# Splitting the output weights during self-attention and joining two blocks of a decoder layer

### What does this kernel compute?

```python
scores = jnp.einsum('bkgqd,bkmd->bkgqm', qg, k) / np.sqrt(HEAD_DIM)
scores = jnp.where(causal, scores, -jnp.inf)
attn = jax.nn.softmax(scores, axis=-1)
out = jnp.einsum('bkgqm,bkmd->bkgqd', attn, v)
...
x = _layernorm(x + out @ Wo)                     # self-attention, 4 x 512 rows of 1024
...
k_, v_ = jnp.split(kv @ Wkv + bkv, 2, axis=-1)   # the context product, 4 x 64 rows
```

### What was edited?

One block holds attention, projection and context product: each engine runs its attention part and goes straight on with its projection part, and semaphores of attention stand where the barrier stood. GpSimd splits the output weights, 256 of the 8192 columns in each group: the high part after the first normalisation of a step sequence, the rest after the second. The last group makes no next scores, exponentials or normalisations. GpSimd splits the projection's first 128 rows before the last merge. The context's inputs get tiles of their own in place of the used-up weights, and two chunks of its weights are loaded after the last projection tile.

```diff
+            WQ = KD * D // NG
+
+            def split_w_hi(n):
+                nc.gpsimd.tensor_tensor(cell_p[:, 0:1], c.ones[:], c.ones[:], ALU.mult)
+                at = bass.ds(n * WQ, WQ)
+                nc.gpsimd.tensor_tensor(w_part[0][:].rearrange("p k n -> p (k n)")[:, at], w_raw[:].rearrange("p k n -> p (k n)")[:, at],
+                                        c.ones[:].to_broadcast([P, WQ]), ALU.mult).then_inc(w_hi, 1)
+
+            def split_w_lo(n):
+                pool.wait_ge(w_hi, n + 1)
+                nc.gpsimd.tensor_tensor(cell_p[:, 1:2], c.ones[:], c.ones[:], ALU.mult)
+                at = bass.ds(n * WQ, WQ)
+                nc.gpsimd.tensor_tensor(w_part[1][:].rearrange("p k n -> p (k n)")[:, at], w_raw[:].rearrange("p k n -> p (k n)")[:, at],
+                                        w_part[0][:].rearrange("p k n -> p (k n)")[:, at], ALU.subtract).then_inc(w_split, 1)
+
+            def step(n, first=False, last=False, loading=False):
                 for j in range(GQ):
-                    normalise(n + (j + 2) // GQ, (j + 2) % GQ)
+                    if not last or j + 2 < GQ:
+                        normalise(n + (j + 2) // GQ, (j + 2) % GQ)
+                    if j == 0 and not first:
+                        pool.wait_ge(w_loaded, 16 * n if loading else 16 * KD)
+                        split_w_hi(n - 1)
+                    if j == 1 and not first:
+                        split_w_lo(n - 1)
                     if j == 2 and not first:
                         merge(n - 1)
...
+            step(NG - 1, last=True)
+            split_w_hi(NG - 1)
+            split_w_lo(NG - 1)
+            state["split_first"](pool)
             merge(NG - 1)
...
-            for k in range(KD):
-                nc.scalar.copy(w[0][:, k, :], w_raw[:, k, :]).then_inc(w_hi, 1)
...
-            for k in range(KD):
-                dve.wait_ge(w_hi, k + 1)
-                nc.vector.tensor_tensor(w[1][:, k, :], w_raw[:, k, :], w[0][:, k, :], ALU.subtract).then_inc(w_split, 1)
...
-            sp.wait_ge(ct_split, 1)
-            load_wkv(4)
-            sp.wait_ge(wkv_split, 1)
-            load_wkv(5)
             sp.wait_ge(o_split[1], 2 * B)
             load_wkv(6)
             load_wkv(7)
+            for s in range(2):
+                sp.wait_ge(summed[s], 2 * B + CR)
+            load_wkv(4)
+            load_wkv(5)
...
+        def project_tensor(pe):
+            pe.wait_ge(state["w_split"], NG)
+            pe.wait_ge(state["raised"], TPB * GQ * NG)
             with pe.Fori(0, B) as b:
```

More of the change, by code:

```diff
@@ L70, in project_qkv @@
         w = [sb(f"wqkv{n}", [P, KD, NKV * GW], F32R) for n in ("h", "l")]
+        x_high = sb("xTh", [P, 2, KD, L], F32R)
         w_raw = sb("w_raw", [P, 4, WH])
         x_raw = sb("x_raw", [P, 2, L])
-        x = [sb(f"xT{n}", [P, 2, KD, L], F32R) for n in ("h", "l")]
+        x = [x_high, sb("xTl", [P, 2, KD, L], F32R)]
         cs = sb("cs", [P, TPB, 2, HD])
@@ L395, in load_first_group, with attend @@
     load_v(sp, g, 0)
-def attend(nc, c, groups, attended, wo, w_raw, w_loaded):
+UNITS = 3
+def attend(nc, c, groups, attended, wo, w_raw, w_part, state):
     with ExitStack() as ctx:
@@ L410, in attend @@
         low, total, share = (sb(n, [P, GQ, TPB]) for n in ("low", "total", "share"))
-        UNITS, RING = 3, 4
+        RING = 4
         sc = ctx.enter_context(nc.psum_tensor("sc", [P, RING, BANK], F32))
@@ L420, in attend @@
         shifted = [sem(f"shifted{half}", 32) for half in range(2)]
-        block = ctx.enter_context(nc.Block())
+        w_loaded, w_hi, w_split = sem("w_loaded"), sem("w_hi"), sem("w_split")
+        cell_p = sb("cell2a", [P, 2])
+        state.update(scored=scored, raised=raised, mixed=mixed, out_copied=out_copied, merged=merged, w_split=w_split)
         TW = 3 * P
@@ L432, in staged, with attend_sync @@
             return v_pad[:, bass.ds(n % 2, 1), :, places, :].rearrange("p s k a d -> p (s k) a d")
-        @block.sync
-        def _(sp):
+        def attend_sync(sp):
             def shift(n, half, slot):
@@ L443, in step @@
                 for j in range(GQ):
-                    sp.wait_ge(scored, UNITS * (GQ * (g - 1) + j) + UNITS)
-                    load_q(sp, groups, j, q_group)
+                    if q_group is not None:
+                        sp.wait_ge(scored, UNITS * (GQ * (g - 1) + j) + UNITS)
+                        load_q(sp, groups, j, q_group)
                     if j == 0 and (not isinstance(g, int) or g > 2):
@@ L449, in step @@
                         shift(g - 2, 0, 1 - slot)
-                    if j == 3:
+                    if j == 3 and q_group is not None:
                         sp.wait_ge(v_staged, g)
@@ L455, in step @@
                 if wo_at is not None:
+                    if not isinstance(wo_at, int) or wo_at:
+                        sp.wait_ge(w_loaded, 16 * wo_at)
                     sp.dma_start(w_raw[:, bass.ds(wo_at, 1), :], wo[bass.ds(wo_at * P, P), :].rearrange("(k p) n -> p k n", p=P)).then_inc(w_loaded, 16)
@@ L466, in _ @@
                 step(2 * m + 2, 1, 2 * m + 2, 2 * m + 3)
-            step(NG - 1, 0, NG - 1, 0)
-            step(NG, 1, 0, None)
+            step(NG - 1, 0, NG - 1, None)
+            step(NG, 1, None, None)
             shift(NG - 2, 1, 0)
@@ L471, in _, with attend_tensor @@
             shift(NG - 1, 1, 1)
[L472 to L480, removed]
+        def attend_tensor(pe):
             def score(n, slot, lap, j, u, first=False):
@@ L525, in mix, with step, ahead @@
                     last.then_inc(mixed, 1)
-            def step(n, lap, parity):
+            def step(n, lap, parity, last=False):
                 for j in range(GQ):
-                    ahead = lambda u: score(n + 1, 1 - parity, lap + parity, j, u)
-                    turn_p(n + (j + 1) // GQ, (j + 1) % GQ, 0)
+                    def ahead(u):
+                        if not last:
+                            score(n + 1, 1 - parity, lap + parity, j, u)
+                    if not last or j < GQ - 1:
+                        turn_p(n + (j + 1) // GQ, (j + 1) % GQ, 0)
                     ahead(0)
-                    turn_p(n + (j + 1) // GQ, (j + 1) % GQ, 1)
+                    if not last or j < GQ - 1:
+                        turn_p(n + (j + 1) // GQ, (j + 1) % GQ, 1)
                     ahead(1)
@@ L543, in _, with attend_scalar @@
             pe.wait_ge(zeroed, 3)
-            with pe.Fori(0, NG // 2) as m:
+            with pe.Fori(0, NG // 2 - 1) as m:
                 step(2 * m, m, 0)
                 step(2 * m + 1, m, 1)
-        @block.scalar
-        def _(act):
+            step(NG - 2, NG // 2 - 1, 0)
+            step(NG - 1, NG // 2 - 1, 1, last=True)
+        def attend_scalar(act):
             def stage_v_hi(n, first=False):
@@ L570, in split_hi, with step, later, following @@
                 nc.scalar.copy(turned_to(0, j, part), turned_in(part)).then_inc(pT_hi, 1)
-            def step(n, first=False):
+            def step(n, first=False, last=False):
                 for j in range(GQ):
-                    later = lambda u: exponent(n + (j + 3) // GQ, (j + 3) % GQ, u)
-                    following = lambda part: split_hi(n + (j + 1) // GQ, (j + 1) % GQ, part)
+                    def later(u):
+                        if not last or j + 3 < GQ:
+                            exponent(n + (j + 3) // GQ, (j + 3) % GQ, u)
+                    def following(part):
+                        if not last or j + 1 < GQ:
+                            split_hi(n + (j + 1) // GQ, (j + 1) % GQ, part)
                     later(0)
@@ L584, in step @@
                     later(2)
-                    if j == 1:
+                    if j == 1 and not last:
                         stage_v_hi(n + 1, first=first)
@@ L595, in _, with attend_vector @@
             step(0, first=True)
-            with act.Fori(1, NG) as n:
+            with act.Fori(1, NG - 1) as n:
                 step(n)
+            step(NG - 1, last=True)
             copy_out(NG - 1, 1)
-        @block.vector
-        def _(dve):
+        def attend_vector(dve):
             def stage_v_lo(n):
@@ L628, in _ @@
                 split_lo(0, 0, part)
-            with dve.Fori(0, NG) as n:
+            with dve.Fori(0, NG - 1) as n:
                 for j in range(GQ):
@@ L638, in _, with attend_gpsimd @@
                     find_lowest(n + 1, j, 2)
-        @block.gpsimd
-        def _(pool):
+            for j in range(GQ - 1):
+                split_lo(NG - 1, j + 1, 0)
+                split_lo(NG - 1, j + 1, 1)
+                if j == 0:
+                    invert(NG - 1, GQ - 1)
+        def attend_gpsimd(pool):
             def normalise(n, j):
@@ L656, in merge @@
                 nc.gpsimd.tensor_tensor(rows, rows, others, ALU.add).then_inc(merged, 1)
-            def step(n, first=False):
-                for j in range(GQ):
-                    normalise(n + (j + 2) // GQ, (j + 2) % GQ)
```

(119 more changed lines are left out.)

### What does the profiler show before the change?

The page is one execution under the profiler, slowest core; times in us unless marked ns, Lnnn a source line. Parts: engine busy times, 40 slices in busy tenths (PEclk is TensorE's granted clock), DMA queues, the critical chain, the costliest instruction groups (busy, mean ns, idle before and its releaser), DMA issues. The chain is left out here.

```text
span 2288.1 us, 39531 instructions
## 1 busy us (share of the span) xinstructions
PE 2213.4 (97%) x12466; PEld 1889.0 (83%) x12466; DVE 1666.9 (73%) x2973; ACT 1102.9 (48%) x2453; POOL 974.3 (43%) x1106
## 2 busy tenths in 40 slices
PE   8999999999999799989999999989999999989997
PEld 7888788888888688978888888878888888879997
DVE  4765499999999644547777777777777777776665
ACT  4221299999999200353443433443344433444442
POOL 4554288888888666212222222212222222232221
PEclk9999999999999899999999999999999999999998
DMA  5444255444444263632122212263122212132111
GB/s 191 150 132 133 90 139 146 111 110 110 110 110 100 100 229 149 239 129 74 55 73 73 73 55 73 74 216 115 55 73 73 73 56 72 55 121 74 73 63 48
DMA packets 134041, 240.07 MB, mean 105 GB/s; under 512 B 50176, under 2 KB 59392, under 8 KB 133984
## 3 DMA queue, kind: packets, MB, share of 16 engines
q1 hardware_dynamic: 127648, 216.26, 30.4%
q10 hardware_dynamic: 6336, 23.07, 2.5%
HBM read 165.87 MB, written 52.43 MB: 95 GB/s over the span
## 5 line engine op out<-in xcount | busy, mean ns | idle before, releaser
L1348 DVE TENSOR_TENSOR acc<-o_ps,acc 128x512 f32<-128x512 f32 x504 | 337.7, 687 | 103.7 <-PE o_ps L1187 96.2
L646 POOL TENSOR_TENSOR probs<-probs,share 128x128 f32<-128x128 f32 (+3 forms) x520 | 360.2, 724 | 70.2 <-DVE share L615 70.2
L1422 POOL TENSOR_TENSOR xp<-xp,xshare 128x512 f32<-128x512 f32 x64 | 66.8, 1044 | 636.4 <-DVE xshare L1337 636.4
L1258 ACT CAST uh<-gu_ps 64x512 fp32r<-64x512 f32 x256 | 148.8, 581 | 305.2 <-PE gu_ps L1147 302.0
L565 ACT ACTIVATE probs<-sc,low 128x128 f32<-128x128 f32 (+3 forms) x524 | 292.3, 605 | 0.0
L1323 DVE TENSOR_TENSOR ul<-gu_ps,uh 64x512 fp32r<-64x512 f32 x256 | 176.3, 689 | 86.4 <-ACT uh L1258 84.6
L619 DVE TENSOR_TENSOR pTl<-tp,pTh 128x512 fp32r<-128x512 f32 (+1 forms) x258 | 210.2, 815 | 6.6 <-ACT pTh L570 1.1
L1157 PE MATMUL s_ps<-x1Th,gh 128*128 128x512 f32 x512 | 208.8, 408 | 1.5 <-DVE x1Tl L1354 0.8
L1415 POOL TENSOR_TENSOR xwol<-xwo_raw,xwoh 128x512 fp32r<-128x512 f32 x128 | 161.7, 1295 | 113.4 <-ACT xwoh L1252 113.4
L1187 PE MATMUL o_ps<-uh,xpTh 128*128 128x512 f32 x504 | 203.7, 404 | 2.3 <-DVE acc L1348 2.3
L1157 PE MATMUL s_ps<-x1Tl,gh 128*128 128x512 f32 x512 | 202.9, 396 | 0.0
(11 more groups left out here) (224 smaller groups left out, 5504.4 us busy)
## 6 DMA issues: line engine op xcount, KB each, us to landing
wq_raw<-in_wqT_dram SPq DMA_DIRECT2D x32, 1024.0 KB, 4.9
xwo_raw<-in_xa_wo_dram SPq DMA_DIRECT2D x32, 1024.0 KB, 4.8
qT<-qs SPq DMA_DIRECT2D x396, 64.0 KB, 1.8
x_raw<-in_xT_dram SPq DMA_DIRECT2D x32, 256.0 KB, 3.1
qs<-qk_hi SPq DMA_DIRECT2D x32, 256.0 KB, 2.0
qs<-qk_lo SPq DMA_DIRECT2D x32, 256.0 KB, 2.0
rest<-both SPq DMA_DIRECT2D x64, 128.0 KB, 2.2
attended<-both SPq DMA_DIRECT2D x64, 128.0 KB, 2.3
```

The lines of the kernel that those rows point to most:

```text
L646: nc.gpsimd.tensor_tensor(s, s, share[:, j, q:q + 1].to_broadcast([P, PW[q]]), ALU.mult).then_inc(shared, 1)
L1348: nc.vector.tensor_tensor(a, sum_bank(n, t, j), a, ALU.add).then_inc(added[j], 1)
```

### What were the times without the change?

| | |
|---|---|
| time, median of 3 | 2290.62 us (2290.35 to 2291.04) |
| the profiled execution: its time, its span | 2289.83 us, 2288.1 us |
| busy share of the span | PE 97%, DVE 73%, ACT 48%, POOL 43% |
| attention, 290 to 734 us (444.00 us): busy | PE 440.09, ACT 443.74, DVE 421.13, POOL 379.50 us |
| 748 to 766 us (18.00 us): busy | PE 4.84, DVE 12.07, ACT 9.91, POOL 12.44 us; granted TensorE clock 0.62 |
| 766 to 930 us (164.00 us): busy | PE 164.00 us; granted clock 1.00 |
| projection tiles in steady state | one every 10.88 us (rows' split starts at 829.26 and 840.14) |

### What was predicted before the run?

TensorE was taken to bound attention groups and projection tiles, other engines the stretch between. 2290.6 us less 13 at that stretch plus 6 in the groups gave 2284 us, 8 in 10 between 2275 and 2294.

### Faster or slower?

The changed kernel is slower by 2.6%.

What follows compares the result with a forecast made beforehand.

Steps and rivals of the forecast that it cites:

- The bound at the seam: Between attention and projection, engines other than TensorE set the time; at most 15.2 us can be won, 13 us expected.
- the last link: Between attention and projection, GpSimd's remaining work up to the first rows' split holds TensorE's start until near 749.5.
- the lowered clock: In the first projection tile, 1 us added to 10.9 us, so that the tile ends near 761.5.
- paced by the weight split: Before the change, the weight split set the first projection tile's pace; it ended near 774.7, 26.1 us after attention.
- The size of the parts: In each attention group, GpSimd's two 256-column weight parts take about 0.7 and 0.8 us, filling gaps of 0.60 and 0.73.
- the price of their overrun: In the attention groups, each weight part overruns by some 0.1 us: 0.2 us a group, 6 us in 31 groups.
- the merge's overrun: In attention groups, the normalisation after the merge begins at once; that step takes 3.97 us start to start, not 3.4.
- The way to the other side: GpSimd's parts cost 0.6 us a group, 19 us, ending near 2296 us; chance of slower by over 0.2%: 0.20.
- The barrier only moves: After the projection, the moved barrier and later loads of two context chunks, landing well before use, were given no cost.

### Why was the prediction wrong?

The prediction was 2284 us, a gain of 13 us at the seam between attention and projection less 6 us in the attention groups; the kernel took 2350.23 us, against 2290.83 us before.

**The main cause of the loss.** In 22 of 30 attention groups one VectorE instruction, the subtraction that makes the rest of the values, took 3.2 us instead of 0.36, because it had to wait until GpSimd had finished the four instructions of its next normalisation; such groups are 17.1 to 18.1 us long instead of 14.3, and the groups together took 69.0 us more. Without that instruction, and with all of GpSimd's new work in place, the kernel took 2282.9 us; with the second weight part moved behind the merge, the instruction took 0.36 us in every group and the kernel 2283.3 us; with only the two parts added to the kernel before, it took 2363.0 us.

**The bound at the seam held, one reading of it did not.** It was said that TensorE there waited for others, that 15.2 us could be won at most, and that GpSimd would become the last link, with TensorE starting near 749.5. Counted from the merge of group 29, it started 19.28 us after it, which is 749.45 on the scale of before, behind 3.55 us of waiting for GpSimd. The first tile then took 13.4 us where 11.9 were forecast, as the lowered clock cost 2.5 us instead of 1, so the gain was 11.8 us instead of 13. That the first tile before was "paced by the weight split" is not in the trace: TensorE waited for no weights within it, and its 13.0 us were long because it began at the lower clock (pairs of matmuls 0.85 us apart at first, 0.45 us later). Nor did the new place of the weight split bring the gain: with the block joined and the weights split at the projection's start, as before, the kernel took 2283.55 us and the seam was some 11 us shorter.

**The size of the parts held, the price of their overrun did not.** The two weight parts of a group were put at 0.7 and 0.8 us and took 0.72 and 0.84 us. The overrun was priced at 0.2 us a group, 6 us in all, and no run shows such a price. With all parts in place and only VectorE's subtraction left out, groups took 14.30 us, as before; with the second part behind the merge they took 14.35 us, 1.3 us more over 29 groups. In the changed kernel the 7 groups that begin with a subtraction that got through are 0.11 to 0.14 us longer, 0.9 us together; the other 22 hold 68.1 of the 69.0 us.

**The step that failed** is the one from the overrun to its price: "each part overruns by some 0.1 us; 0.2 us a group in 31 groups is 6 us". It took a late GpSimd for a delay that adds up, and priced it by the merge's overrun, from which the next step recovers. It did not ask which instruction of VectorE begins in the moment that moves. Before, the normalisation ahead of the merge (in which GpSimd adds the two halves of a finished group) waits for VectorE in each group, so the two engines run in step, and the subtraction always falls 1.07 to 1.09 us behind the merge's start, where it gets through. The part took that wait away, the subtraction came 0.1 to 0.2 us earlier against the merge, and in 22 of 23 cases it lost its place to the normalisation. The loss is not 0.2 us a group but 2.4 us, and nearly all of it is this collision.

The trace of before had a sign that the two engines get in each other's way, at the seam, while VectorE made the weights' rests from two inputs in SBUF:

```profile
757.32 1.05 POOL L831 TENSOR_TENSOR cell1p<-ones 128x1 f32<-128x1 f32 x1
```

An instruction of this shape took 0.20 us at 774.72, when the rests were done, and the same instruction 0.19 us in the changed kernel (at 816.92), where VectorE makes no rests beside it.

The way to the other side that was named, GpSimd's parts at 0.6 us a group "through waits or slower operations beside VectorE", with 2296 us, was in the right direction, and a quarter of the true size: 2.4 us a group; and it was VectorE's instruction that became long beside GpSimd, not GpSimd's parts.

**"The barrier only moves"** was not quite so. From the last projection matmul to the first of the feed-forward part the changed kernel takes 3.6 us more. Of that 1.2 us lie between the start of the context product's last copy and the next transposes (0.9 us before, 2.1 after). TensorE's waits for a DMA of later rows in cross-attention grew from 1.1 to 2.9 us. From the context product's first copy to the feed-forward part, the three other kernels with the joined block (the second part moved, the subtraction left out, the parts left out) take 3.0 to 4.2 us more than before, and the kernel before with the parts alone 0.3 us. So it came with the joined block and what was changed around it, and not with the weight parts; which of these it was is open.

**A rule that bears on it.** The Trainium skill, page "SBUF — State Buffer", section "Who interferes with whom", says that a VectorE instruction with two inputs in SBUF contends with a GpSimd instruction that reads SBUF, and that the one issued first has the shared ports while the other is fully blocked. The trace agrees that one of the two waits for the other: the subtraction has two such inputs and took 3.19 us beside a normalisation of 2.75 us. The ports themselves show in no run here. The section "Summary: rules for kernel authors" of that page of the Trainium skill has the second one blocked until the first finishes. Measured was more: the subtraction began at 518.56, while the merge ran and 0.29 us before the normalisation, and ended only when the merge and all four instructions of the normalisation had; the measurement decides.

### What carries over to other kernels?

Before work is put into another engine's idle gaps, ask what the gap synchronises: a wait can be what keeps two engines in a harmless order. List the instructions of VectorE with two inputs in SBUF and see what GpSimd runs beside them, since a shift of 0.1 us was worth 2.8 us here; where the work must go in, put it behind the sensitive point, as moving one part by two steps turned +59 us into -7. Ask first whether the work has to move at all: here the joined block with the weights split at the projection's start took 2283.55 us, and with the parts at a harmless place 2283.31 us. And when an instruction's median duration jumps ninefold while its shape is the same, read it as a wait.

### What did the runs show of the hardware?

- VectorE's 128 x 128 subtraction, 0.36 us when it got through, took 3.18 to 3.27 us when it came up against a run of four GpSimd instructions of together 2.75 us, in 22 cases of the changed kernel and 24 of the kernel with the parts alone; it did not get in between the four.
- It ended at one of two moments: 1.43 to 1.45 us after the merge's start, right behind the merge, or 4.13 to 4.16 us, right behind the normalisation. Which of the two it was went with about 0.1 us: in both kernels all that began 1.07 us or more behind the merge's start got through, and of those that began 0.97 us or less behind it all but one in each kernel waited (these took 0.48 and 0.54 us).
- After one such wait TensorE had been busy for 0.04 of 2.10 us, and the next 3.40 us were granted a clock of 0.52, the lower level; then it was 0.99 again.
